# A two-hop graph kernel on one core: the high/low split of a block as one 2048-column instruction instead of two of 1024

### Which function is being tuned?

```
h  = relu(layernorm(x))
e  = rows of h, each plus a scaled product with W_u (first 2048 rows) or W_i
h2 = adj @ (adj.T @ e)
x  = x + layernorm(h2) * gamma + beta + h
T0 = relu(layernorm(x))
T1 = adj @ T0
T2 = 2 * (adj @ T1) - T0
T3 = 2 * (adj @ T2) - T1
x  = x + T0 @ w[0] + T1 @ w[1] + T2 @ w[2] + T3 @ w[3] + bias
```

### What was edited?

Each block is split by one instruction of 2048 columns on ScalarE and one on VectorE. `hiB` becomes a ring of four whole blocks; `loB` has no buffer of its own any more, but is written over the block in its ring slot, so a slot is loaded again only when the block's products are done. The semaphores `b_hi`, `b_lo` and `b_used` count blocks instead of halves, and TensorE waits for the low part once a block. The work at row ends moves: the copies `accS` and `accX` come after two further blocks' `hi` instead of one, the copies out of `fin` a block later, the event of a B row a block later, and the low part of T2 is taken out of the event and placed a block after it.

```diff
-HR = 4
+HB = 4
-        hiB = at("hiB", HI0 - 4096, [P, HR, 2, RB], F32R)
-        loB = at("loB", LO0, [P, HR, 2, RB], F32R)
+        hiB = at("hiB", HI0 - 4096, [P, HB, TB, RB], F32R)
+        loB = at("loB", RING0, [P, RING, TB, RB], F32R)
...
             for n in range(NB, len(CHUNKS)):
-                sp.wait_ge(b_lo, 2 * (n - RING) + 2)
+                sp.wait_ge(b_used, n - RING + 1)
                 load_b(n)
...
-            def hi_b(b):
-                n, h = divmod(b, 2)
+            def hi_b(n):
                 slot = (RING - 1 + n) % RING
-                if h == 0:
-                    act.wait_ge(blk_in[slot], 16 * (n // RING + 1))
-                if b >= HR:
-                    act.wait_ge(b_used, b - HR + 1)
-                elif b < HR - 1:
+                act.wait_ge(blk_in[slot], 16 * (n // RING + 1))
+                if n >= HB:
+                    act.wait_ge(b_used, n - HB + 1)
+                elif n < HB - 1:
                     act.wait_ge(strip_used, 2 * LAST)
                 else:
                     act.wait_ge(h_row, NB)
-                a.activation(hiB[:, (b + 1) % HR, :, :], blkT[:, slot, 2 * h:2 * h + 2, :], ACT.Copy).then_inc(b_hi, 1)
+                a.activation(hiB[:, (n + 1) % HB, :, :], blkT[:, slot, :, :], ACT.Copy).then_inc(b_hi, 1)
 
             def row_ends(b):
...
-                if b - 2 in CLOSES:
-                    q = CLOSES[b - 2]
-                    n = (b - 2) // 2
-                    act.wait_ge(b_used, b - 1)
+                if b - 4 in CLOSES:
+                    q = CLOSES[b - 4]
+                    n = (b - 4) // 2
+                    act.wait_ge(b_used, n + 1)
                     if q:
                         act.wait_ge(fin_ready, q)
                     a.activation(accS[:, :], accs[:, BANK[n], :], ACT.Copy).then_inc(acc_copied, 1)
-                if b - 4 in CLOSES:
-                    q = CLOSES[b - 4]
+                if b - 6 in CLOSES:
+                    q = CLOSES[b - 6]
...
-            def lo_b(b):
-                n, h = divmod(b, 2)
+            def lo_b(n):
                 slot = (RING - 1 + n) % RING
-                dve.wait_ge(b_hi, b + 1)
-                if b >= HR:
-                    dve.wait_ge(b_used, b - HR + 1)
-                else:
-                    dve.wait_ge(strip_used, 2 * LAST)
-                v.tensor_tensor(loB[:, b % HR, :, :], blkT[:, slot, 2 * h:2 * h + 2, :], f32(hiB[:, (b + 1) % HR, :, :]),
+                dve.wait_ge(b_hi, n + 1)
+                v.tensor_tensor(loB[:, slot, :, :], blkT[:, slot, :, :], f32(hiB[:, (n + 1) % HB, :, :]),
                                 ALU.subtract).then_inc(b_lo, 1)
+
+            def t2_low(q):
+                rows = tiles(JOBS[q][1])
+                dve.wait_ge(T2_hi, q - NB + 1)
+                v.tensor_tensor(T0l[:, rows, :], t2[:, :, :], f32(T0h[:, rows, :]), ALU.subtract).then_inc(T2_lo, 1)
...
-                if 0 <= b < NP:
-                    lo_b(b)
-                if b - 4 in CLOSES:
+                if 0 <= b < NP and b % 2 == 0:
+                    lo_b(b // 2)
+                if b - 4 in CLOSES and CLOSES[b - 4] >= NB:
                     event(CLOSES[b - 4])
+                if b - 6 in CLOSES and CLOSES[b - 6] < NB:
+                    event(CLOSES[b - 6])
+                if b - 6 in CLOSES and NB <= CLOSES[b - 6] < 2 * NB:
+                    t2_low(CLOSES[b - 6])
...
-                pe.wait_ge(b_lo, b + 1)
+                    pe.wait_ge(b_lo, n + 1)
...
-                    hi, lo = hiB[:, (b + 1) % HR, kk, :], loB[:, b % HR, kk, :]
+                    hi, lo = hiB[:, (n + 1) % HB, k, :], loB[:, slot, k, :]
...
-                last.then_inc(b_used, 1)
+                if h == 1:
+                    last.then_inc(b_used, 1)
```

More of the change, by code:

```diff
@@ L70 @@
 ZERO_ORDER = [7, 6, 5, 8, 9, 4, 3, 2, 1, 0]
-ZERO_PAIR = {}
+ZERO_USE = {}
 CLOSES, X_CLOSES, JOB_OF, BANK, BANK_AFTER = {}, {}, {}, {}, {}
@@ L83, in plan @@
         if kind in "XY" and r == NB - 1:
-            ZERO_PAIR[j] = 2 * n + 2
+            ZERO_USE[j] = n + 1
         if last and kind == "X":
@@ L161, in build @@
         LO0 = HI0 + HA * 4096
-        SP0 = LO0 + HR * 4096
+        SP0 = LO0 + 16384
         assert SP0 + 3328 + arena_base <= SBUF_END
@@ L399, in zero @@
             def zero(r):
-                pool.wait_ge(b_used, ZERO_PAIR[r])
+                pool.wait_ge(b_used, ZERO_USE[r])
                 pool.wait_ge(pair_ready, NB if r == NB - 1 else NB - 1)
@@ L522, in hi_b @@
                     act.wait_ge(h_row, NB)
-                a.activation(hiB[:, (b + 1) % HR, :, :], blkT[:, slot, 2 * h:2 * h + 2, :], ACT.Copy).then_inc(b_hi, 1)
+                a.activation(hiB[:, (n + 1) % HB, :, :], blkT[:, slot, :, :], ACT.Copy).then_inc(b_hi, 1)
             def row_ends(b):
-                if b - 2 in X_CLOSES:
-                    r = X_CLOSES[b - 2]
-                    n = (b - 2) // 2
-                    act.wait_ge(b_used, b - 1)
+                if b - 4 in X_CLOSES:
+                    r = X_CLOSES[b - 4]
+                    n = (b - 4) // 2
+                    act.wait_ge(b_used, n + 1)
                     act.wait_ge(fin_ready, JOB_OF["B", r])
                     a.activation(accX[:, :], accs[:, BANK[n], :], ACT.Copy).then_inc(x_copied, 1)
-                if b - 2 in CLOSES:
-                    q = CLOSES[b - 2]
-                    n = (b - 2) // 2
-                    act.wait_ge(b_used, b - 1)
+                if b - 4 in CLOSES:
+                    q = CLOSES[b - 4]
+                    n = (b - 4) // 2
+                    act.wait_ge(b_used, n + 1)
                     if q:
@@ L549, in row_ends @@
                         a.activation(T0h[:, tiles(r), :], t2[:, :, :], ACT.Copy).then_inc(T2_hi, 1)
-                if b - 12 in CLOSES and CLOSES[b - 12] < NB:
-                    r = CLOSES[b - 12]
+                if b - 16 in CLOSES and CLOSES[b - 16] < NB:
+                    r = CLOSES[b - 16]
                     act.wait_ge(pair_t, r + 1)
@@ L567, in _ @@
                 b = u - B0
-                if 0 <= b < NP:
-                    hi_b(b)
+                if 0 <= b < NP and b % 2 == 0:
+                    hi_b(b // 2)
                 row_ends(b)
@@ L735, in event @@
                                     ALU.add).then_inc(fin_done, 1)
-                    dve.wait_ge(T2_hi, q - NB + 1)
-                    v.tensor_tensor(T0l[:, rows, :], t2[:, :, :], f32(T0h[:, rows, :]),
-                                    ALU.subtract).then_inc(T2_lo, 1)
                 if kind == "D":
@@ L875, in products_b @@
                         pe.wait_ge(T2_lo, JOB_OF["C", j] - NB + 1)
-                pe.wait_ge(b_lo, b + 1)
+                    pe.wait_ge(b_lo, n + 1)
                 bank = BANK[n]
+                slot = (RING - 1 + n) % RING
                 for kk in range(2):
```

### Where does the old version spend its time?

How to read it: one execution, slowest core, us unless ns; L and a number is a source line. 1 busy time by engine, 2 the same in 40 slices (tenths; PEclk the granted TensorE clock), 3 DMA queues, 4 the chain that set the end, 5 groups by cost and what they waited for, 6 DMA issues and landing times.

```text
span 1341.6 us, 20886 instructions
## 1 busy us (share of the span) xinstructions
PE 1285.4 (96%) x8313; PEld 1076.8 (80%) x8313; DVE 867.7 (65%) x907; ACT 862.0 (64%) x956; POOL 94.1 (7%) x110
## 2 busy tenths in 40 slices
PE   5999999999999999999998998999999999999998
PEld 5999999999999999999954666777778777777666
DVE  4214444444444444444448998888888888999997
ACT  2356665665566566656624877777767667778886
POOL 1300000000000000000001211111112100000000
PEclk9899999999999999999999899999999999999999
DMA  5599999999999999999866999999888889999993
GB/s 175 188 415 387 318 318 324 322 321 322 324 319 329 322 325 322 321 321 320 308 229 218 353 367 355 352 353 355 344 327 344 307 315 345 384 398 407 409 421 139
DMA packets 106195, 436.84 MB, mean 326 GB/s; under 512 B 14668, under 2 KB 14708, under 8 KB 66164
## 3 DMA queue, kind: packets, MB, share of 16 engines
q1 hardware_dynamic: 105360, 434.45, 89.3%
q0 software_dynamic: 384, 1.05, 0.2%
q10 hardware_dynamic: 356, 0.02, 0.0%
HBM read 328.01 MB, written 107.48 MB: 325 GB/s over the span
## 4 chain that ended last, share of the span: by engine, by line
PE 84%; DVE 7%; issue 4%; ACT 4%; DMA 0%; DVEq 0%; ACTq 0%
PE t_acc L782 20%; PE psT L780 14%; PE acc L805 7%; PE accs L884 7%; PE acc L806 6%; PE accs L887 6%; DVE loB L707 6%; PE accs L889 5%; PE accs L888 5%; PE accs L885 5%; ACT hiB L523 3%; PE acc L803 3%; PE t_acc L839 1%; PE fin L909 1%; PE hcb L817 1%
## 5 line engine op out<-in xcount | busy, mean ns | idle before, releaser
L707 DVE TENSOR_TENSOR loB<-blkT,hiB 128x1024 fp32r<-128x1024 f32 x420 | 505.6, 1263 | 58.2 <-ACT hiB L523 56.9
L782 PEld LDWEIGHTS t_acc<-evec,nat 128*128 128x128 f32 x3200 | 465.3, 196 | 16.1
L782 PE MATMUL t_acc<-evec,nat 128*128 128x64 f32 x3200 | 470.7, 250 | 0.0
L523 ACT ACTIVATE hiB<-blkT 128x1024 fp32r<-128x1024 f32 x420 | 423.8, 1055 | 48.9 <-PE accs L889 36.5
L780 PE MATMUL psT<-ident,nat 128*128 128x128 f32 x1600 | 448.5, 280 | 0.0
L633 DVE TENSOR_TENSOR loA<-aT,hiA 128x1024 fp32r<-128x1024 f32 x180 | 220.7, 1226 | 332.6 <-ACT hiA L461 332.6
L454 ACT ACTIVATE aT<-psT 128x1024 f32<-128x1024 f32 x200 | 205.1, 1026 | 259.7 <-PE psT L780 259.7
L780 PEld LDWEIGHTS psT<-ident,nat 128*128 128x128 f32 x1600 | 308.4, 193 | 8.7
L884 PE MATMUL accs<-hiB,vw 128*128 128x512 f32 x440 | 192.8, 438 | 19.1 <-DVE loB L707 18.1
L461 ACT ACTIVATE hiA<-aT 128x1024 fp32r<-128x1024 f32 x180 | 188.6, 1048 | 0.0
L885 PE MATMUL accs<-loB,vw 128*128 128x512 f32 x440 | 176.9, 402 | 0.0
(11 more groups left out here) (103 smaller groups left out, 661.6 us busy)
## 6 DMA issues: line engine op xcount, KB each, us to landing
blkT<-scr SPq DMA_DIRECT2D x210, 1024.0 KB, 6.6
nat<-in_adj SPq DMA_DIRECT2D x100, 1024.0 KB, 9.3
scr<-aT SPq DMA_DIRECT2D x100, 1024.0 KB, 10.9
xin<-in_x SPq DMA_DIRECT2D x5, 256.0 KB, 5.3
pscr<-xin SPq DMA_DIRECT2D x1, 1280.0 KB, 12.8
part<-pscr SPq DMA_DIRECT2D x1, 1280.0 KB, 9.4
result<-outacc POOLq DMA_DIRECT2D x8, 128.0 KB, 5.9
result<-outacc SPq DMA_DIRECT2D x2, 128.0 KB, 2.0
```

The source lines that it names most:

```text
L523: a.activation(hiB[:, (b + 1) % HR, :, :], blkT[:, slot, 2 * h:2 * h + 2, :], ACT.Copy).then_inc(b_hi, 1)
L707: v.tensor_tensor(loB[:, b % HR, :, :], blkT[:, slot, 2 * h:2 * h + 2, :], f32(hiB[:, (b + 1) % HR, :, :]), ALU.subtract).then_inc(b_lo, 1)
L782: last = mm(t_of[J % 2][:, k, :], nat[:, s % NAT, m, k * P:(k + 1) * P], evec[:, i * TB + m, :], start=i == 0 and k == 0 and m == 0, stop= ...
```

### How long did it take before?

| | before |
|---|---|
| median time | 1343.27 us |
| the profiled execution's own time | 1343.8 us |
| its span | 1341.6 us |
| TensorE (PE) busy | 1285.4 us, 96% |
| VectorE (DVE) busy | 867.7 us, 65% |
| ScalarE (ACT) busy | 862.0 us, 64% |
| DMA | 436.84 MB, mean 326 GB/s |
| `loB` subtractions | 420, busy 505.6 us |
| `hiB` copies | 420, busy 423.8 us |

### What happened to the run time?

Change in run time: -3.1%.

The changed kernel takes 1300.62 us (median of 4 runs, 1299.54 to 1302.75) against 1343.31 us: the ratio is 0.9691, interval [0.9679, 0.9702], 42.7 us less. The profiled execution spans 1298.0 us.

The account below looks back on a forecast made before the run. No engine alone was taken to set the pace throughout; TensorE did from 950 to 1050 us. Of the 31 us ceiling 17 were expected, plus 4 from 780-850: 1343 - 21 = 1322 us, range 1300 to 1341.

Parts of the forecast that it names:

- One merged block saves about 85 ns, over 210 blocks 18 us of VectorE.: VectorE's subtractions in the sweeps: merging two lo instructions saves about 85 ns a block, 18 us over 210 blocks.
- The hi ring of four blocks should also remove perhaps half of the 55 us of waiting for hi.: VectorE idling before lo in the sweeps: a four-block hi ring removes perhaps half of its 55 us wait.
- Row ends still interrupt.: Row ends in the sweeps: they still interrupt, so the gain stays below the ceiling; no size of its own.
- The ceiling of 31 us.: TensorE in three slack stretches: at 4.58 matmuls per us, 1197 matmuls need 261 us instead of 292.
- The slower end: row copies and TensorE waiting for longer hi instructions, 31 us, ending near 1353.: Row ends: 29 copies, and TensorE behind, each wait another 1055 ns for hi, 31 us in all; slower 0.11.
- Later refill of the slots at a DMA share of 0.99.: Ring slots: refilled only after the products, with DMA share already 0.99 in 1150-1250; no size of its own.

### Why was the prediction right in its range, but mostly not for its reasons?

The main cause of the 42.7 us: the work at row ends was moved one block further behind the splits, and the hi ring was made deep enough for two blocks to be split ahead of it. With these two and the old 1024-column halves the kernel took 1301.05 us (ratio 0.9687, [0.9673, 0.9702]), the whole gain. Merging the halves on top gives 1300.62, no difference that the intervals can tell. Which part of "deep ring" it takes (room for hi, or lo written over its block) was not separated, nor was a ring of three blocks tried.

- **The direction and the time.** 1322 us with 1300 to 1341 was forecast, 1300.62 measured, at the very edge of the range: the gain was 42.7 us where 21 were expected. The two sources that the forecast named, shorter VectorE work and the deeper ring, brought nothing by themselves, and the source that it booked as a loss brought the gain. That the time fell inside the range is in good part luck.
- **"One merged block saves about 85 ns, over 210 blocks 18 us of VectorE."** The saving is real, and about of that size. From 750 us on lo kept VectorE busy 491.4 us for 408 halves in the kernel before, 485.7 us for 409 halves with the deep ring and the new row ends, and 466.8 us for 204 blocks in the changed kernel: 2409, 2375 and 2288 ns a block. Where only the length differs, that is 87 ns. These instructions overlap on their engine: with the deep ring, the new row ends and halves one took 1257 ns on the mean, but busy time divided by count is 1188. The Trainium skill, page "VectorE: DVE Perf Modes", section "The TRN2 errata — SBUF-src ops pay a fixed extra latency per instruction", gives a float32 tensor_tensor add as (N + 151) / 0.96 ns; worked out from that, 1224 ns for 1024 columns and 2291 for 2048. The trace of these subtractions agrees for the single instruction, with medians of 1218 and 2287 ns. By that rule a merged block would save 157 ns, an estimate of 33 us over 210 blocks; it counts no overlap, and the measured 87 ns decide. But the saving did not shorten the run. With deep ring, new row ends and halves, TensorE read 100.00 us of 100 busy with 477 matmuls from 850 to 950 us and VectorE 96.98; merged, VectorE read 91.09, and TensorE 99.59 with 473. There the time went into slack of VectorE. From the last C row's end to the last D row's, where VectorE reads full or nearly so in both (50.00 and 49.46 of 50 us from 1200 to 1250), merging brought nothing either, 98.5 us against 98.4. There the merged kernel's chain has, at 1214 us, a return through one hi of 1.91 us and one lo of 2.31 that the halves' chain hasn't at the same row end; whether such returns use up the whole saving was not worked out.
- **"The hi ring of four blocks should also remove perhaps half of the 55 us of waiting for hi."** This step failed. The ring alone left the kernel at 1343.49 us (ratio 1.0003) and VectorE's wait for hi at 61.7 us, 56.9 before. I took ScalarE's wait for a free buffer as the reason that hi came late. When that wait went from 48.3 to 1.6 us, ScalarE stood at the copy of the closed sum (`accS`) for 70.6 us instead of 37.7, and at the copy of the transposed result (`pairT`) for 38.2 instead of 14.8. The limit on how far it runs ahead was the place of these copies in its order, not the ring alone.
- **"Row ends still interrupt."** They were counted as a loss to subtract, though the change moved them, and were the lever. The trace of the kernel before had it: from 780 us on ScalarE stood 36.5 us at `accS` and 93 us at all its row-end copies together, against 45.3 us ahead of its splits. With the new places alone and the shallow ring the kernel took 1329.63 us (ratio 0.9906). The deep ring is worth nothing alone and some 28 us on top of them (1329.63 to 1301.05). Of the places, moving the copies of closed sums with the deep ring brings 18 us (ratio 0.9866, 1323.81 against 1341.8 us on the same chip), and gives nearly all that the C and D rows gained. The rest, down to 1301.05 us, comes from the other moves together, the copies out of `fin`, the events and `pairT`, most of it in the B rows; these were not tried one by one.
- **The ceiling of 31 us.** This is the term that was mis-sized. The forecast took 950 to 1050 us, where TensorE read 98.17 us busy with 458 matmuls, as its full rate. The changed kernel did 494 there (the two hundreds do not hold the same rows, so the counts compare only roughly); at that rate the ceiling would have been some 50 us, an estimate. The busy time of TensorE's weight loads shows the room that its matmul time hides: 78.78 us of that stretch before, 84.87 after. The Trainium skill, page "Perfetto Trace Analysis", section "Identifying the Most-Contended Engine", says that matmul busy time is not a good measure of how close TensorE is to its limit, and to use the share of weight loads (and of peak flops) instead. The trace agrees: a matmul is shown as 0.39 us long, but the next starts after 0.23, so a gap of up to 0.16 us between starts does not show as idle time.
- **The slower end: row copies and TensorE waiting for longer hi instructions, 31 us, ending near 1353.** It did not come in the changed kernel: `finish` waited for `accS` 3.3 us in all. The danger of longer instructions was real all the same, and larger: merged blocks with the deep ring and the old row ends took 1451.25 us. But there it was not the copy that waited for a hi. A whole hi (1.91 us) and a whole lo (2.30 us) stood behind the copy, and TensorE ran out of split blocks and stood still for 2.06 us at the row end looked at.
- **Later refill of the slots at a DMA share of 0.99.** It cost nothing that the profile shows. Loads went on at 421 GB/s in 1200 to 1250 us, the median time from issue to landing rose from 6.6 to 7.4 us, and of ScalarE's 22.2 us of idle time before hi all but 0.2 is put down to TensorE.

### What carries over to other kernels?

When an engine takes its instructions in the order of the program, a copy that waits for the engine downstream is a barrier: how much is prepared ahead of it is set by where it stands in the program, and here a deeper ring bought nothing until the copies were moved. Move such work back and deepen the ring together: here the deep ring alone gained 0 us, the moved work alone 12 to 14, and both 42. Merge instructions only after that, since a longer unit makes each remaining barrier dearer (108 us slower than the kernel before with the barriers in the old places, part of it the clock, as told below), and here it gained nothing measurable once they were moved.

### What was not expected of the hardware?

With merged blocks, the deep ring and the old row ends (1451.25 us) TensorE's granted clock fell as well: 0.88 from 850 to 950 us, where the kernel before had 1.00. At one row end of that run TensorE stood still for 2.06 us, went on at 1347.84 us at the full clock, and then the chain goes on like this (start, us, what):

```profile
1348.80 0.24 PE accs L879
...
1350.45 0.43 PE accs L879
...
1353.81 0.23 PE accs L878
```

```profile
1350.00:1354.00 4.00, 4.00 (x12) 3.17 (x12) 4.00 (x4) 3.72 (x3) 0.76 (x1) 0.61 0.98 356
```

The second fence is the stretch from 1350 to 1354 us, its granted clock (0.61) third from the end; from 1340 to 1343 us, before the stop, it was 1.00. The 512-column matmuls first start every 0.24 us, then every 0.43 for some 3 us, and then every 0.23 again. That is 1.8 times as long, near the ratio of the two levels of the clock, 2.4 and 1.2 GHz. So part of the loss in that run is the clock and not the waiting; how much was not separated.
